# The order of two pairs of score products inside an attention slot on TensorE

**Trace summary.** How to read it: one execution, slowest core, us unless ns; L and a number is a source line. 1 busy time by engine, 2 the same in 40 slices (tenths; PEclk the granted TensorE clock), 3 DMA queues, 4 the chain that set the end, 5 groups by cost and what they waited for, 6 DMA issues and landing times. The chain is left out here.

```text
span 3785.4 us, 82881 instructions
## 1 busy us (share of the span) xinstructions
PE 3202.0 (85%) x21556; PEld 2207.5 (58%) x21557; DVE 2064.7 (55%) x6724; ACT 1826.7 (48%) x4950; POOL 1318.0 (35%) x1827
## 2 busy tenths in 40 slices
PE   2998399989889988898898898999701899999999
PEld 2987155555555555555555555555401677777776
DVE  4674266666666666666665666666556333333332
ACT  0111167667666666666666676666500222222222
POOL 5577433343343343333333443343230111111111
PEclk9999599999999999999999999999855999999999
DMA  7794222222322323322322222232150011111110
GB/s 151 181 215 108 70 72 68 74 71 72 74 71 71 75 67 74 74 66 72 76 68 72 70 75 73 67 75 71 36 141 0 26 34 35 34 36 33 35 33 23
DMA packets 208006, 268.27 MB, mean 71 GB/s; under 512 B 26566, under 2 KB 171139, under 8 KB 204975
## 3 DMA queue, kind: packets, MB, share of 16 engines
q1 hardware_dynamic: 179104, 222.60, 24.0%
q0 software_dynamic: 24336, 39.55, 4.0%
q10 hardware_dynamic: 4224, 3.11, 0.4%
HBM read 183.28 MB, written 82.57 MB: 70 GB/s over the span
## 5 line engine op out<-in xcount | busy, mean ns | idle before, releaser
L866 DVE TENSOR_REDUCE neg_max<-psS 91x1 f32<-91x273 f32 x2304 | 878.3, 431 | 446.6 <-PE psS L571 271.9
L739 ACT ACTIVATE Pr<-psE 91x273 f32<-91x273 f32 x2304 | 788.0, 396 | 361.6 <-PE psE L581 264.9
L571 PE MATMUL psS<-Ks,Qs 96*91 96x273 bf16 x2304 | 554.4, 302 | 191.6 <-DVE neg_max L866 176.5
L581 PE MATMUL psE<-Qs,Ks 104*91 104x273 bf16 x2304 | 523.0, 296 | 15.9 <-ACT Pr L739 8.4
L571 PEld LDWEIGHTS psS<-Ks,Qs 96*91 96x91 bf16 x2304 | 266.9, 125 | 355.1 <-DVE neg_max L866 256.5
L1567 POOL DMA_INDIRECT out_rows<-res,dest x144 | 141.6, 983 | 835.2 <-DVE res L1519 827.9
L1273 PE MATMUL psH<-w_sb,xfTC 128*128 x1152 | 397.4, 488 | 0.9 <-ACT xfTC L1322 0.6
L1099 POOL DMA_INDIRECT routed_rows<-row,slot x192 | 188.1, 979 | 602.5 <-DVEq L973 543.4
L591 PE MATMUL psAttn<-Pr,V 128*32 128x273 f32 x4608 | 396.8, 417 | 0.0
L1507 DVE COPY hidT<-psTr 128x384 f32<-128x384 f32 x144 | 80.3, 558 | 535.5 <-PE psTr L1283 535.5
L1078 POOL TENSOR_TENSOR qk_r<-qk_f,parts 96x273 f32<-96x273 f32 x256 | 175.3, 685 | 564.7 <-ACT qk_f L774 564.7
(11 more groups left out here) (220 smaller groups left out, 5019.4 us busy)
## 6 DMA issues: line engine op xcount, KB each, us to landing
qk_parts<-parts SPq DMA_DIRECT2D x256, 153.6 KB, 3.0
img<-in_x SPq DMA_DIRECT2D x28, 1344.0 KB, 19.6
Qs<-qk_parts SPq DMA_DIRECT2D x128, 153.6 KB
Qs<-qk_parts SPq DMA_DIRECT2D x192, 102.4 KB
Ks<-qk_parts SPq DMA_DIRECT2D x64, 307.1 KB
rowC<-routed_rows SPq DMA_DIRECT2D x144, 98.0 KB, 1.9
h_in<-h_rows SPq DMA_DIRECT2D x64, 204.8 KB
Ks<-qk_parts SPq DMA_DIRECT2D x64, 204.8 KB
```

The lines of the kernel that those rows point to most:

```text
L571: nc.tensor.matmul(psS[u % 3][0:P, 0:NTOK], Qs[par][0:KH, hd, P * qt:P * qt + P], Ks[par][0:KH, hd, :], start=True, stop=True).then_inc(sc ...
L581: nc.tensor.matmul(psE[u % 2][0:P, 0:NTOK], Ks[par][0:SHIFTED, 4 * g + j, P * kt:P * kt + P], Qs[par][0:SHIFTED, 4 * g + j, :], start=True ...
L739: nc.scalar.activation(Pr[u % 12][0:P, :], psE[u % 2][0:P, 0:NTOK], ACT.Exp).then_inc(exped, 1)
L866: nc.vector.reduce_max(neg_max[par][:, qt, 4 * g + j:4 * g + j + 1], psS[u % 3][0:P, 0:NTOK], AX.X, negate=True).then_inc(maxed, 1)
```

**Old kernel.**

| what | before |
|---|---|
| median of 3 runs (lowest to highest) | 3790.63 us (3781.7 to 3800.54) |
| the profiled execution: its time, its span | 3787.09 us, 3785.4 us |
| busy share of the span: TensorE matmul, VectorE, ScalarE, GpSimd | 85%, 55%, 48%, 35% |
| busy in the attention, 1400 to 1800 us: TensorE, VectorE, ScalarE | 355.62, 250.76, 269.92 of 400 us |
| granted TensorE clock in that stretch | 0.96 |
| plain scores (L571), whole span: count, busy, idle before them | 2304, 554.4 us, 191.6 us |
| shifted scores (L581), whole span: count, busy, idle before them | 2304, 523.0 us, 15.9 us |
| exponentials in the stretch 1000 to 2400 us | 1412, so 39.2 images in 1400 us |

**Computes.**

```python
# h: (64, 273, 192) float32
x = layernorm(h)
qkv = einsum('bne,fe->bnf', x, w_qkv) + b_qkv           # 12 heads of 16
q, k, v = split(qkv); q = q * 16 ** -0.5
attn = softmax(einsum('bhqd,bhkd->bhqk', q, k) + 1.0)    # 273 x 273 for each head
out = einsum('bhqk,bhkd->bhqd', attn, v)
h = h + einsum('bne,fe->bnf', out, w_out) + b_out
# layernorm, routing and experts follow
```

**Change tried.** In every slot the two shifted scores now stand ahead of the two plain scores in TensorE's list. What follows them in the slot (the products with V, the `misc` piece) stays where it is, and no other engine's list is changed.

```diff
@@ -689,6 +689,8 @@
                 n = b + 1
                 for i in range(SLOTS):
                     k = i + LEAD
+                    shifted_score(b, par, 2 * i)
+                    shifted_score(b, par, 2 * i + 1)
                     if k < SLOTS:
                         score(b, par, 2 * k)
                         score(b, par, 2 * k + 1)
@@ -697,8 +699,6 @@
                             pe.wait_ge(stack_loaded, 128 * n + 128)
                         score(n, 1 - par, 2 * (k - SLOTS))
                         score(n, 1 - par, 2 * (k - SLOTS) + 1)
-                    shifted_score(b, par, 2 * i)
-                    shifted_score(b, par, 2 * i + 1)
                     if i == 1 and tail:
                         weigh(b - 1, 1 - par, 8)
                     elif i % 2 and i > 1:
```

**Effect.** The kernel needs nearly the same time, 0.41% more.

With the change the kernel took 3806.9 us (median of 20 runs, 3798.69 to 3827.45), against 3794.45 us before (20 runs, 3781.7 to 3809.75). The ratio is 1.0041, with a 95% interval of 1.0026 to 1.0055: some 12 to 16 us slower, beyond the noise and within half a per cent. The profiled execution took 3817.59 us, more than the median; 9.5 us of its difference from the profile of before lie ahead of the attention, in code that the change does not touch.

A forecast was written before the change was run, and what follows sets the result against it. TensorE's own work was taken to bound most slots and VectorE some. Unchanged work and waits for maxima (0 us) plus 6 us of shifted pairs waiting for ScalarE gave 3796 us, from 3757 to 3835 us in 8 of 10 cases.

The forecast's parts named there:

- within 0.5%: Whole kernel: the case that its time changes by no more than 0.5% either way, chance 0.46.
- The waits for VectorE's maxima stay as they are, 0 us: Attention, ahead of plain scores: TensorE's list is a cycle, so waits such as the 0.71 us one should stay; 0 us.
- About one shifted pair per image loses 0.1 us to ScalarE, 6 us in all: Shifted pair behind the misc piece: ScalarE has 0.24 us less, costing some 0.1 us an image, 64 x 0.1 = 6 us.

**Why the prediction had the direction and missed the size.**

The forecast was 3796 us, 5 us more than before, with a range of 3757 to 3835 us and "within 0.5%" as the likeliest case; the time was 3806.9 us, 0.41% slower. The time lies in the range and moved the way that was forecast, but by 12 to 16 us. Two steps of the sum were wrong and the clock had no term in it, so that the sign came out is in part luck: the cost that gave it in the forecast is not the one that made the kernel slower.

**The main cause.** Most of the loss comes from inside the hardware loop: with the new order only in the 60 images of the loop the kernel was 0.25% slower (0.13 to 0.37%), with the new order only in the four images outside it 0.12% (-0.04 to 0.28%). In the loop the loss lies in a few iterations, in which TensorE's granted clock stays at half for 10 us or more around the turn of the loop: 7 of 30 iterations with the change and 9 with the new order in the loop alone, where it was 1 before. An image with such a stretch takes 36 to 37 us and not 34.2 to 34.7 us. Six more of them are 9 to 12 us. What supports this as the cause: when TensorE was given 1.7 us of products that nobody reads in its wait at the turn of the loop, the changed order went from 3806.9 to 3785.2 us and its median clock from 0.934 to 0.951, the old order only from 3792.8 to 3788.0 us and from 0.937 to 0.942, and the changed order was then no slower than the old one. Its long stretches fell from 7 to 2 of 30. Products that nobody reads do none of the kernel's work, so what they save has to come another way, and the clock is what is seen to change: the waits for ScalarE were nearly as long with them as without (44.0 against 46.6 us in 1400 us).

The timed runs say the same more weakly. Over 143 of them, of eight kernels, each with a level of its own, a microsecond more at half clock goes with 0.28 us more time (0.25 to 0.31). The whole change has on average 35 us more at half clock (mean granted clock 0.933 against 0.937), which by this slope stands for about 10 us and leaves 7 us (5 to 9); with the new order in the loop alone it is 8.1 us and leaves 0.3 (-2.4 to 3.0). This is an association, and the slope does not carry over from one kernel to another: the fill took 138 us of half clock from the changed kernel, 39 us by the slope, and its mean time fell by 22 us. A few long stretches cost more than the same time in many short ones, and the mean does not tell them apart.

**"The waits for VectorE's maxima stay as they are, 0 us" was wrong.** The argument was that the list is a cycle, with the same products between one plain pair and the next. It holds for where a wait could end, but it left out that a wait in front of a plain pair disappears if the shifted pair ahead of it is held up first, or fits into it. TensorE's idle time ahead of plain scores fell from 114.3 to 55.0 us in 1400 us; a 0.71 us wait for VectorE in slot 11 became one of 0.58 us for ScalarE, and the wait at the turn of the loop fell from 3.25 to 2.42 us (medians of 29). With the new order in slots 0 and 1 alone, where the shifted pair runs before TensorE's wait at the turn and no longer behind it, the kernel was 4.7 us faster, which is not clear of noise.

**"About one shifted pair per image loses 0.1 us to ScalarE, 6 us in all" named waits that came, but they are not the loss.** The shifted pair follows the previous small piece of other work directly, and ScalarE, which copies that piece before its exponentials, has 0.24 us less. The idle time ahead of shifted scores rose from 5.1 to 46.6 us in 1400 us, and weight loads that waited for ScalarE from 221 to 483, 12 an image, where the forecast had one costly place an image. In the median iteration this and the waits for VectorE that disappear balance: the first image of an iteration took 34.58 us before and 34.40 us after, the second 36.84 and 36.87 us. With the new order in slots 2 to 17 alone the kernel was 16.7 us slower at an unchanged mean clock (median 0.938). That is no price of these waits either: in its trace the median first image took 34.56 us, as before, and about 10 of the 14.5 us that its 60 images in the loop took more lie in four images with a stretch of 13.7 us at half clock.

**The clock was not in the forecast at all.** At each turn of the loop VectorE is idle for 3.4 to 4.5 us with nothing to wait for, TensorE then waits for its maximum (2.9 to 3.9 us before, 1.9 to 3.0 us after), and around the end of this wait its clock is at half (1.2 instead of 2.4 GHz) in nearly every iteration. The Trainium skill, "TensorE: Matmul & The Clock Gate", section "HAM oscillation — how this bites in real kernels", describes this form, with a DMA as what is waited for: a wait of TensorE in each iteration of a loop, after which its next products run at half clock, every time anew. This trace agrees: 27 of 30 iterations before and 29 of 30 after have such a stretch. Here it was hardly the number of stretches that grew but the length of some. In one image with a stretch of 10.2 us (1082.3 to 1118.4 us of the trace after the change) TensorE has no wait left in its first 21 us, so it is the slower products that cost the time.

**What stays open.** Why the stretches are longer was not settled. In the changed order the wait at the turn ends 0.25 us before the products with V of slot 1 in most iterations, in the old one 0.48 us, because the shifted pair has moved ahead of it. In three traces each stretch that began 1.2 us or more after the start of these products lasted 10.2 us (1 before, 6 after, 7 with the new order in the loop alone). Neither explains the length: with the new order in slots 0 and 1 alone the wait also ends 0.25 us before them, two stretches began that late, and none of the 30 was longer than 6.8 us; and the four stretches of 13.7 us with the new order in slots 2 to 17 began 1.2 to 1.5 us before these products. Each trace is one execution, and the counts of 1, 7 and 9 rest on one trace each; the mean clock over 20, 12 and 54 runs (0.933 with the change, 0.934 with the new order in the loop alone, 0.937 before) agrees with them. The part of the images outside the loop is not clear of noise in the time (4.6 us, -1.5 to 10.6). In the traces these four images took 130.1 to 136.7 us together with the new order and 121.6 to 126.5 us with the old one. The first image, from its first shifted score to the products with V of the next image, took 37.0 us after and 32.1 us before: three waits of 0.36, 0.58 and 0.58 us for ScalarE are new in it, and its mean clock was 0.86 instead of 0.97. How much of its loss is the waits' and how much the clock's was not separated. Here are two of these waits:

```profile
496.62 0.61 PE L581 MATMUL psE<-Qs,Ks 104*91 104x273 bf16 x2 [0.58 <-ACT Pr L739]
...
500.21 0.60 PE L581 MATMUL psE<-Qs,Ks 104*91 104x273 bf16 x2 [0.58 <-ACT Pr L739]
```

**What to carry to other kernels.**

When instructions are reordered in the list of the engine that bounds a kernel, ask for each what stands between its input's producer and it, and count the other engine's in-between work too: moving a pair of scores directly behind the pieces that ScalarE has to copy more than doubled the number of weight loads that waited for it, from 221 to 483. A wait that disappears at another place does not show up as a gain when a later wait takes its time, so compare the length of a whole iteration and not sums of idle time: these fell here, from 119.4 to 101.6 us, while the kernel became slower. Where TensorE's clock falls after a wait at the turn of a loop, look at the granted clock iteration by iteration before looking for a missing 0.3% in the instructions: a mean can stay the same (0.937 and 0.938) while a few long stretches replace several short ones and the kernel loses 16.7 us. Then try filling the wait.

**What the runs showed of the hardware.**

The turn of the hardware loop left VectorE idle for 3.4 to 4.5 us, over the 29 turns of each of the two traces, before and after, with no wait in it, and TensorE, which depends on it, for 2.9 to 3.9 us before the change and 1.9 to 3.0 us after. With 1.7 us of this time filled with products, 25 of 30 iterations still had a stretch at half clock with the old order, where 1.7 us of the wait were left (median); with the changed order, where 0.9 us were left (median), 2 of 30 had one right after the turn, where 1.5 and 2.6 us of the wait were left, and 5 one of 3.4 us some 7 us later, after another wait. A short stretch around the turn costs little: the first image of an iteration took, by the mean of each kernel, 33.5 to 33.9 us without one, 34.2 to 34.6 us with a stretch of 3.4 us at half clock and 34.6 to 34.7 us with one of 6.8 us. With one of 10.2 us it took 36.1 us and with one of 13.7 us 36.9 to 37.1 us. The same kernel's mean clock varied from run to run, from 0.927 to 0.937 over 20 runs of the changed one, and its time with it, from 3827.45 us at 0.927 to 3798.69 us at 0.935. The Trainium skill says in "TensorE: Matmul & The Clock Gate", section "What's actually happening", that the number of products of one kernel that run at half clock varies from run to run with the phase of the gate at the kernel's start. These runs agree that it varies; what it varies with they do not show.
